# Tail of the attention units and entry of the feed-forward part: another order of loads, splits, maxima and sums, in one block

### Which function is being tuned?

```python
def fp4_quant_dequant(x):
    xb = x.reshape(shape[:-1] + (shape[-1] // BLOCK, BLOCK))
    scale = jnp.maximum(jnp.max(jnp.abs(xb), axis=-1, keepdims=True) / 6.0, 1e-12)
    xn = xb / scale
    return (_GRID[jnp.searchsorted(_MID, jnp.abs(xn))] * jnp.sign(xn) * scale).reshape(shape)
...
x = x + attention(layernorm(x), ctx, ctx, wq, bq, wk, bk, wv, bv, wo, bo)   # softmax(q k / sqrt(32)) v, 16 heads
y = layernorm(x)
h = silu(fp4(y) @ fp4(w_gate).T) * (fp4(y) @ fp4(w_up).T)                   # 1408 wide
x = x + fp4(h) @ fp4(w_down).T
```

### What does the change do?

- In unit g = 1 of the last batch GpSimd, not VectorE, makes the low part of the output weights, ahead of its scaling of the attention rows; ScalarE makes their high part one piece later and issues their load.
- The SyncE queue loads the sums before the attention rows, stores and reloads the reciprocals before the maxima are stacked, and loads the first two groups of feed-forward weights at the start of unit g = 1, not at its end. After unit g = 2's products it loads the second tile's attention rows before it stacks the maxima.
- In unit g = 2 of the last batch one maximum stands in each slot until they are used up, and the turned maxima come one head earlier. In the last unit the four pieces of the second output projection stand at slots 3 to 6, not 5 to 8.
- In the last unit GpSimd adds the sums of two heads and VectorE those of the other two (before: three and one). GpSimd scales the second tile's attention before it computes the ratios of the first tile's y.
- Attention and feed-forward part are one block: the meeting of the engines between them goes, and semaphores on the last products and the last stored attention take its place. The store of the last attention stands behind the loads of weights.
- In step 0 VectorE, ScalarE and TensorE have another order: the residual and layer norm come before the quantisation codes of h, the four groups of down weights are split between other pieces of work on VectorE, and TensorE starts the down products with the groups that are ready, ahead of turning y. The down weights are laid out by chunk of their inner dimension for that.

```diff
...
-LAST_SLOTS = {2: (1, 2, 3, 4), 3: (5, 6, 7, 8, 11)}
+LAST_SLOTS = {2: (1, 2, 3, 4), 3: (3, 4, 5, 6, 11)}
...
         for c in range(NCH // 2):
-            if c < 2 - h % 2:
+            if c < 2 - h % 2 or last and g == 2:
                 main += maxima[:1]
...
             main.append(("scores", h, c))
-            if (h, c) == (HG - 1, 1) and next_unit:
+            if (h, c) == ((HG - 2, 1) if last and g == 2 else (HG - 1, 1)) and next_unit:
                 main.append(("turn",))
...
-                sp.wait_ge(ctx_lo_ready, ctx_lo_count(B - 1, KC - 1))
-                sp.dma_start(s.wo_raw, woT.rearrange("(c p) n -> p c n", p=P)).then_inc(s.wo_loaded, 16)
-                sp.dma_start(s.bv[:, :], bv).then_inc(s.bv_loaded, 16)
-
...
                     sp.wait_ge(att_stored[k], 64 * (B - 1))
+                sp.dma_start(recips[:, :], sums_s[:, 0:EARLY_SUMS].rearrange(
+                    "h (s q) -> h s q", s=HEAD_ROWS)).then_inc(sums_in, 16)
                 sp.dma_start(s.att_lo[:, :, :].bitcast(F32), att_s[:, 0:P].rearrange(
                     "(c p) q -> p c q", p=P)).then_inc(s.att_in, 16)
-                sp.dma_start(recips[:, :], sums_s[:, 0:EARLY_SUMS].rearrange(
-                    "h (s q) -> h s q", s=HEAD_ROWS)).then_inc(sums_in, 16)
+                sp.dma_start(s.bv[:, :], bv).then_inc(s.bv_loaded, 16)
...
+
+            def load_early_weights(first_group, end_group):
+
+                sp.wait_ge(v_ready, NCH * B)
+                for k in range(first_group, end_group):
+                    first, end = W_GROUPS[k]
+                    sp.dma_start(s.early_items(first, end).bitcast(F32),
+                                 w_s[first:end].rearrange("n p c q -> p n c q")).then_inc(s.w_loaded[k], 16)
...
-
-                    sp.wait_ge(v_ready, NCH * B)
-                    for k in range(EARLY_GROUPS):
-                        first, end = W_GROUPS[k]
-                        sp.dma_start(s.early_items(first, end).bitcast(F32),
-                                     w_s[first:end].rearrange("n p c q -> p n c q")
-                                     ).then_inc(s.w_loaded[k], 16)
+                    load_early_weights(2, EARLY_GROUPS)
                 elif g == 2:
...
                         load_early()
+                    elif last and g == 1:
+                        load_early_weights(0, 2)
                     for n, k in enumerate(k for kind, k in plans[g, last][1] if kind == "T"):
...
                         store_recips()
+                        load_late(0)
+                    elif last and g == 2:
+                        load_late(2)
                     if not (last and g == G - 1):
...
+
+            def output_weights_lo(c):
+
+                pool.wait_ge(wo_hi_ready, c + 1)
+                nc.gpsimd.tensor_tensor(s.wo_lo[:, c, :], s.wo_raw[:, c, :], s.wo_hi[:, c, :].bitcast(F32),
+                                        ALU.subtract).then_inc(wo_lo_ready, 1)
...
                     if last and g == 1:
+                        for c in range(KC):
+                            output_weights_lo(c)
                         pool.wait_ge(s.bv_loaded, 16)
...
                     elif last:
+                        add_bias(nc, pool, s, 1)
+                        scale_att(nc, pool, s, 1)
                         quant.ratios(pool, Y_ITEM, 0, s.y, D)
-                        scale_att(nc, pool, s, 1)
                     pool.wait_ge(pv_done, b * G + g)
-                    for h in range(HG - 1 if last and g == G - 1 else HG):
+                    for h in range(HG // 2 if last and g == G - 1 else HG):
                         pair_sums(b, g, h)
...
                             quant.values(pool, Y_ITEM, 0, s.y, D)
-                            add_bias(nc, pool, s, 1)
...
+
+            def load_output_weights():
+
+                act.wait_ge(ctx_lo_ready, ctx_lo_count(B - 1, KC - 1))
+                act.dma_start(s.wo_raw, woT.rearrange("(c p) n -> p c n", p=P)).then_inc(s.wo_loaded, 16)
...
                                                  ACT.Exp, scale=SCORE_SCALE).then_inc(probs_ready, 1)
-                            if last and g == G - 1 and (h, cp) == (0, 1):
+                            if last and g == G - 1 and (h, cp) == (0, 0):
+                                attention_hi(nc, act, s, 1)
+                            elif last and g == G - 1 and (h, cp) == (0, 1):
                                 quant.magnitudes(act, Y_ITEM, s.y, D)
-                            elif last and g == G - 1 and (h, cp) == (1, 1):
-                                attention_hi(nc, act, s, 1)
                             if g == 0 and cp == 0:
...
                                 ).then_inc(v_ready, 1)
-                                if last and 1 <= k <= KC:
-                                    output_weights_hi(k - 1)
+                                if last and 2 <= k:
+                                    output_weights_hi(k - 2)
                         elif op == "turn":
...
                 else:
-                    dve.wait_ge(last_added, 1)
+                    dve.wait_ge(last_added, h - HG // 2 + 1)
                     nc.vector.tensor_tensor(two, two, probs[:, h, 4 * SQ:6 * SQ], ALU.add
...
-
-            def output_weights_lo(c):
-
-                dve.wait_ge(wo_hi_ready, c + 1)
-                nc.vector.tensor_tensor(s.wo_lo[:, c, :], s.wo_raw[:, c, :], s.wo_hi[:, c, :].bitcast(F32),
-                                        ALU.subtract).then_inc(wo_lo_ready, 1)
...
                                           s.yT_lo[:, :, :])
-                            elif last and kind == "T":
-                                output_weights_lo(k)
                         elif op == "head" and last and (g, at[0]) == (0, 1):
...
                         elif op == "scores" and last and g == G - 1:
-                            if at == [0, 2]:
+                            if at == [0, 1]:
+                                attention_lo(nc, dve, s, 1)
+                            elif at == [0, 2]:
                                 quant.codes(dve, Y_ITEM, s.y, D)
-                            elif at == [1, 1]:
-                                attention_lo(nc, dve, s, 1)
-                                split_weights(0)
+                            elif at[0] == HG // 2 and at[1] > 0:
+                                last_sums(HG // 2, at[1] - 1)
                             elif at == [HG - 1, 1]:
-                                last_sums(0)
+                                last_sums(HG - 1, 0)
                         elif op == "scores" and g == 0 and at[1] == 1:
...
                         quant.scales(dve, Y_ITEM, 0, s.y, D)
+                        split_weights(0)
                     elif last and g == G - 1:
-                        last_sums(1)
+                        last_sums(HG - 1, 1)
                         split_weights(1)
...
                     if last and g == G - 1:
-                        pe.wait_ge(sums_ready, sums_count(b, g, HG - 2))
-                        pe.wait_ge(last_sum_ready, 1)
+                        pe.wait_ge(sums_ready, sums_count(b, g, HG // 2 - 1))
+                        pe.wait_ge(last_sum_ready, HG // 2)
                     else:
...
+            sp.wait_ge(s.pv_done, UNITS)
             for k in range(EARLY_GROUPS, GU_GROUPS):
                 load_weights(k)
+            sp.wait_ge(s.att_ready, UNITS)
+            g, cols = G - 1, slice((B - 1) * SQ, B * SQ)
+            sp.dma_start(att_s[g * P:(g + 1) * P, cols], s.att[:, g % 2, 0:SQ]).then_inc(s.att_stored[g % 2], 16)
+            sp.dma_start(sums_s[g * HG:(g + 1) * HG, cols], s.att[0:P:DK, g % 2, SQ:2 * SQ]
+                         ).then_inc(s.att_stored[g % 2], 16)
             for k in range(2):
...
+            def first_down(i, par):
+                weights_hi(range(GU_GROUPS, len(W_GROUPS)))
+                act.wait_ge(var_ready, i + 3)
+                nc.scalar.activation(s.std[:, :], s.mv[:, 1:2], ACT.Sqrt).then_inc(std_ready, 1)
+                quant.magnitudes(act, h_item(i), hbuf[:, par, :], FF)
+                silu(i, 0)
+                silu(i, 1)
+                h_hi(i, 0)
+                h_hi(i, 1)
+                quant.magnitudes(act, y_item(i), y[:, :], D)
+                silu(i, 2)
+                h_hi(i, 2)
+                attention_hi(nc, act, s, i + 3)
+                hi_of(y_group(i), y_bank(i), yT_hi[:, :, :])
+
...
                 if number(i) and i == 0:
-                    weights_hi(range(GU_GROUPS, GU_GROUPS + 2))
+                    first_down(i, par)
+                    return
                 if has_d(i):
...
             split_weights(range(2, EARLY_GROUPS))
+            dve.wait_ge(s.pv_done, UNITS)
+
+            def first_down(i, par):
+                dve.wait_ge(h_ready, i * 3 + 3)
+                quant.scales(dve, h_item(i), 0, hbuf[:, par, :], FF)
+                residual(nc, dve, s, i + 2, o_bank)
```

(89 more changed lines are left out.)

### Where does the old version spend its time?

The page is one execution under the profiler, slowest core; times in us unless marked ns, Lnnn a source line. Parts: engine busy times, 40 slices in busy tenths (PEclk is TensorE's granted clock), DMA queues, the critical chain, the costliest instruction groups (busy, mean ns, idle before and its releaser), DMA issues. The chain is left out here.

```text
span 1084.2 us, 21132 instructions
## 1 busy us (share of the span) xinstructions
PE 1042.2 (96%) x7196; PEld 880.2 (81%) x7196; DVE 725.1 (67%) x1082; ACT 510.5 (47%) x934; POOL 560.7 (52%) x438
## 2 busy tenths in 40 slices
PE   6979999999999999999999988789999999999998
PEld 6978888888888888888888865677888888888887
DVE  7938667667667676576675764797666666666654
ACT  4533654655646546556465555643333333333321
POOL 3332765765747656657476576555344444444431
PEclk9998999999999999999999997899999999999999
DMA  9686365265373562653635625431111111111000
GB/s 274 215 228 156 83 179 160 73 173 144 103 204 90 160 177 62 171 143 114 179 116 145 181 84 204 129 130 59 59 59 59 58 58 58 57 59 58 21 20 20
DMA packets 92861, 127.97 MB, mean 118 GB/s; under 512 B 13584, under 2 KB 52880, under 8 KB 92816
## 3 DMA queue, kind: packets, MB, share of 16 engines
q1 hardware_dynamic: 91984, 126.34, 40.5%
q10 hardware_dynamic: 832, 1.04, 0.4%
HBM read 63.26 MB, written 26.97 MB: 83 GB/s over the span
## 5 line engine op out<-in xcount | busy, mean ns | idle before, releaser
L1131 DVE TENSOR_REDUCE mx<-max_banks 112x1 f32<-112x752 f32 x256 | 231.8, 934 | 99.1 <-PE max_banks L1259 99.1
L1060 ACT ACTIVATE probs<-score_bank 125x448 f32<-125x448 f32 x384 | 203.6, 542 | 84.4 <-PE score_bank L1280 81.0
L946 POOL TENSOR_TENSOR half_sum<-probs 125x448 f32<-125x448 f32 x95 | 111.2, 1171 | 74.5 <-ACT probs L1060 73.7
L950 POOL TENSOR_TENSOR half_sum<-half_sum,probs 125x448 f32<-125x448 f32 x95 | 111.0, 1169 | 8.9
L281 POOL TENSOR_TENSOR code_h<-raw_buf,ninv_h 128x1408 f32<-128x1408 f32 (+2 forms) x16 | 38.1, 2383 | 113.8 <-DVE ninv_h L272 113.8
L229 PE MATMUL side_bank<-ctx_buf,early_w 128*128 128x376 f32 (+1 forms) x256 | 89.4, 349 | 2.1 <-PEq L326 1.8
L231 PE MATMUL side_bank<-ctx_buf,early_w 128*128 128x376 f32 (+1 forms) x256 | 86.5, 338 | 0.0
L230 PE MATMUL side_bank<-ctx_buf,early_w 128*128 128x376 f32 (+1 forms) x256 | 86.5, 338 | 0.0
L229 PE MATMUL side_bank<-early_w,ctx_buf 128*125 128x512 f32 (+1 forms) x200 | 81.0, 405 | 2.4 <-DVE att_lo L171 2.4
L1425 PE MATMUL side_bank<-probs,v_sb 125*32 125x224 f32 x1536 | 81.5, 362 | 0.0
L230 PE MATMUL side_bank<-early_w,ctx_buf 128*125 128x512 f32 (+1 forms) x200 | 79.5, 398 | 0.0
(11 more groups left out here) (171 smaller groups left out, 2678.3 us busy)
## 6 DMA issues: line engine op xcount, KB each, us to landing
raw_buf<-ctxT SPq DMA_DIRECT2D x8, 1500.0 KB, 7.0
late_kstack<-kT_hi SPq DMA_DIRECT2D x128, 93.8 KB, 2.2
ks_buf<-kT_hi SPq DMA_DIRECT2D x124, 93.8 KB, 3.2
qstack<-q_s SPq DMA_DIRECT2D x96, 112.0 KB, 2.5
wt<-w_items SPq DMA_DIRECT2D x8, 1024.0 KB, 6.4
w_s<-w_T SPq DMA_DIRECT2D x32, 256.0 KB, 2.1
late_kstack<-kT_lo SPq DMA_DIRECT2D x64, 93.8 KB, 2.2
ks_buf<-kT_lo SPq DMA_DIRECT2D x62, 93.8 KB, 3.1
```

Of the source, the lines that this page charges most:

```text
L946: nc.gpsimd.tensor_tensor(two, probs[:, h, 0:2 * SQ], probs[:, h, 2 * SQ:4 * SQ], ALU.add).then_inc(pool_added, 1)
L950: nc.gpsimd.tensor_tensor(two, two, probs[:, h, 4 * SQ:6 * SQ], ALU.add).then_inc(sums_ready, 1)
L1060: nc.scalar.activation(probs[:, h, 2 * cp * SQ:2 * (cp + 1) * SQ], score_banks[(HALF * h + cp) % 2][0:CH, 0:2 * SQ], ACT.Exp, scale=SCORE_ ...
L1131: nc.vector.reduce_max(mx[:, 2 * h + t:2 * h + t + 1], max_banks[0:QT, t, :, 0:KH], AX.XY).then_inc(max_ready, 1)
```

### What were the times without the change?

| | value |
|---|---|
| time, median of 3 | 1084.44 us (1082.92 to 1084.47) |
| the profiled execution | 1086.04 us, span 1084.2 us |
| TensorE matmul busy | 1042.2 us, 96% of the span |
| VectorE busy | 725.1 us, 67% |
| ScalarE busy | 510.5 us, 47% |
| GpSimd busy | 560.7 us, 52% |
| mean granted TensorE clock | 0.981 |

### Did it help?

The edit hardly moved the run time (-0.45%).

| | before | after |
|---|---|---|
| median | 1084.44 us (13 runs, 1079.87 to 1086.02) | 1077.54 us (13 runs, 1076.43 to 1082.06) |
| ratio after / before | | 0.9955, 95% interval 0.9941 to 0.9968 |
| span of the profiled execution | 1084.2 us | 1075.3 us |
| mean granted TensorE clock | 0.981 | 0.987 |

By the ratio the change makes the kernel faster by 0.45%, 3.5 to 6.4 us by the interval, 4.9 us in the middle. The two medians lie 6.9 us apart and the two means 5.4 us; the gain is taken from the ratio here, since it comes with an interval, but it is not known to a microsecond. The forecast was about 9.5 us.

The account below looks back on a forecast made before the run. The prediction took TensorE, busy for 96% of the span, to bound the kernel. Its terms, 3.5 + 3 + 4 - 1, made about 9.5 us, or 1075 us, 8 times in 10 between 1069 and 1081.

Parts of the forecast that it names:

- second output projection: Last attention unit: 2.4 us wait for the attention rows' low part and 1.6 us clock loss; claimed 3.5 us gained.
- entry of the feed-forward part: Entry of the second block: 2.5 us waiting and 1.0 us clock loss, 0.5 us remaining; claimed 3 us gained.
- step 0: Before h is turned: 2.0 us waiting and 2.2 us lost to a clock of 0.55; claimed about 4 us gained.
- late weights: TensorE comes earlier to weights whose loads already run at 355 GB/s; new waits were to cost 1 us.
- wait of 4.9 us for GpSimd's sums in unit 1: Unit 1: GpSimd gets four more pieces, 5.1 us, mostly taken in by 2.9 us idle time; nothing gained.
- 1.6 us counted for the clock: Second output projection: first products ran at a clock of 0.67 for 5 us, a loss of 1.6 us.
- 1 us of the clock: Entry of the second block: a clock of 0.80 over 5 us, counted as 1.0 us.

### Why was the prediction half right?

The prediction said 1075 us (1069 to 1081), faster. The kernel took 1077.54 us, within the range, and 0.45% less by the ratio. But the gain was 4.9 us by the ratio where 9.5 were forecast. By stage the forecast counted 3.5 us for the second output projection, 3 for the entry of the feed-forward part, 4 for step 0, and 1 off for late weights. The profiles show 0.4 us for the projection's unit, 1.85 for the entry, 1.8 for step 0 together with the step behind it, and nothing lost to late weights; and 1.2 us more in the three units ahead of the projection's, for which nothing had been counted. So the time lies inside the range although all three gains came out too small, the projection's above all; a cost that did not come and a small gain that was not foreseen made up for part of it.

- **The wait of 4.9 us for GpSimd's sums in unit 1 was to cost as much as before (0 us).** For that engine this was about right, but the kernel got another wait there. GpSimd's four more pieces took 5.0 us and were largely taken in. With the first weights loaded late again the wait for the sums was 4.2 us, and with VectorE's pieces gone all its sums in the unit but one took 1.1 us, where three had taken 1.6 to 2.4. But the change also issues 2 MB of weight loads ahead of stores whose buffers ScalarE needs again, and the first store took 7.9 us to land where its median is 2.1. TensorE waited 5.7 us for exponentials in the middle of unit 1, and by the end of the unit GpSimd had caught up, so the sums were no longer waited for. The prediction had looked for weights that come late, and not for what their loads hold up behind them. It costs little here, because the two waits hide each other. With the late loads and the low parts of the output weights on VectorE again, so that both causes were gone, units 1 and 2 took 32.8 us, against 37.5 with the change and 38.2 before; of this gain the next unit gave back 2.6 us, for rows of x that came late.
- **The second output projection was to come in time, 3.5 us.** This step failed. Its unit gained 0.4 us and the projection still waited 2.2 us. The attention rows were scaled earlier, as forecast, but the diff puts VectorE's split of the first weights (2.3 us) ahead of their low part, and the prediction overlooked that line. With the split behind it the wait was 0.2 us; yet the unit became only 0.9 us shorter, as the exponentials behind the scaled rows set the rest. So even rightly ordered the term was too large by more than half. The 1.6 us counted for the clock did not come either: over this unit the clock rose from 0.80 to 0.90, but TensorE's busy time fell only from 12.6 to 12.3 us, since much of that time is waiting.
- **The entry of the feed-forward part, 3 us: 2 for the meeting and 1 for the clock.** The first half was right: from the last sums to the first gate and up product 0.66 us after, 2.51 before, 1.85 us gained. The clock came too, 1.00 over the next stretch where it had been 0.91, but nothing of it was kept: from the first such product to step 0's output projection both kernels took 18.00 us. There TensorE is not what binds. The chain begins at ScalarE's first high parts of the weights and goes over VectorE's splits to the gated values, and TensorE waited for these 1.9 us where it had waited 0.3:

```profile
688.03 4.49 DVE L218 TENSOR_TENSOR early_w<-early_w,late_hi 128x2048 fp32r<-128x2048 f32 x2 [1.52 <-ACT late_hi L1685]
```

```profile
699.58 0.44 PE L230 MATMUL gu_banks<-ks_buf,ctx_buf 128*128 128x384 f32 x1 [1.86 <-DVE raw_buf L1763]
```

- **One microsecond was taken off for late weights.** In the changed kernel no engine waited for a load of feed-forward weights. That this term and the 1 us of the clock cancel out, as the two equal lengths of 18.00 us do, is luck.
- **Step 0, 4 us.** That the weights' low parts held up the step was seen rightly, and both halves of the term came: 2.2 us of waits and 2.8 us of busy time at the full clock. Step 0 became 5.0 us shorter. But the step after it became 3.2 us longer, which the forecast did not count: turning y behind all down products keeps VectorE waiting 2.5 us, and behind that stands the first link of the next tile's quantisation. With the order of step 0 put back alone both stretches returned to their old lengths (35.4 and 27.4 us) and the kernel took 1079.06 us; with y turned ahead of the last third of the down products the second stretch fell from 30.6 to 28.4 us and the kernel took 1074.86 us.
- **The change of plan in unit 2 was not priced**, and needed no price: with the old plan unit 2 took 15.8 us and with the new one 16.0 to 16.6. Its 2.4 us less than before go with the clock, 0.79 over the unit where it had been 0.69: the long wait moved from the end of unit 1 to its middle, and unit 1 runs at the lower clock in its place.

The main cause of the measured outcome: step 0's new order (1.8 us net: 5.0 less and 3.2 more, both shown by undoing it), the meeting that went (1.85 us, read from the traces; it was not put back alone), and 1.6 us in the attention units. Of these, 0.5 us is a wait for a row of maxima that went from unit 0, and 0.7 us is the sum of units 1 and 2, where one wait of 4.9 us was exchanged for one of 5.7 us; that is less than the 1.4 us by which these two units vary between executions of the same work. The other moves of the change (the earlier reciprocals, the sums shared two and two, the scaling ahead of the ratios) were not undone one by one. The gain expected in the rest went into waits that stood right behind the ones removed.

### What carries over to other kernels?

When a transfer is moved forward in a queue, look at what now stands behind it, a store that frees a buffer above all, and follow that buffer to the engine that wants it again; here a small store took 7.9 us behind large loads and 2.1 otherwise. A wait removed is worth only the distance to the next one: here the sums on GpSimd, the stores, and the scaled rows stood within a few microseconds of each other, and each undoing showed the next. Compare such stretches only between profiles with the same granted clock: here it alone moved two units by 1.4 us. In a software pipeline, price a reordered step over the step after it too, because what is put last in one step is often what the next one starts from.

### What did the runs show of the hardware?

A wait can cost twice, and the second part is paid where the wait ends: behind 5.7 us without a product TensorE's granted clock was 0.50 for the next 4 us, and behind the wait of 4.9 us it was 0.50 for 3.4 us. Behind the wait of 2.7 us (1.98 us of products in the 4 us before) it stayed at 1.00 in the run with the late loads and the low parts on VectorE:

```profile
643.00:647.00 4.00, 1.98 (x44) 1.07 (x36) 2.34 (x4) 0.04 (x1) 3.86 (x3) 1.00 0.65 184
647.00:651.00 4.00, 3.34 (x29) 2.59 (x30) 1.82 (x3) 1.09 (x2) 1.89 (x2) 1.00 0.73 246
```

It is not a matter of the wait alone. The gap of 2.5 us at the old meeting was followed by nine products at the low clock, most of them 0.43 us behind the one before, where at full speed it is 0.23 us. And one and the same wait of 1.86 us at the entry was followed by a clock of 0.65 in the kernel with y turned earlier, where the entry then took 19.53 us, and by 1.00 in the changed kernel, where it took 18.00:

```profile
698.00:702.00 4.00, 4.00 (x17) 4.00 (x16) 3.83 (x4) 1.12 (x2) 3.29 (x4) 0.65 0.97 361
```

```profile
700.00:704.00 4.00, 4.00 (x25) 3.96 (x24) 3.71 (x4) 1.01 (x2) 3.30 (x4) 1.00 1.00 379
```

So the same program can come out 1.5 us longer or shorter in one stretch by the clock alone.

An elementwise piece of GpSimd with operands in SBUF (the on-chip memory) is stretched by one of VectorE's beside it. VectorE's 2.28 us piece of two SBUF inputs ran beside GpSimd's ratios in unit 3 and these took 3.03 us; with that piece moved away, 1.06 us, and then the values of y, beside which it now ran, took 3.04 us. The changed kernel:

```profile
670.28 3.03 POOL L282 TENSOR_TENSOR code_w<-wt,ninv_w 128x512 f32<-128x512 f32 x1
```

and with the piece moved:

```profile
673.79 1.06 POOL L282 TENSOR_TENSOR code_w<-wt,ninv_w 128x512 f32<-128x512 f32 x1
...
678.59 3.04 POOL L306 TENSOR_TENSOR wt<-code_w,scale_w 128x512 f32<-128x512 f32 x1 [0.63 <-DVE code_w L299]
```

VectorE's piece took 2.28 us in both places, and two of its size took 4.49 us with GpSimd idle, so it was not stretched itself. The Trainium skill, in "GPSIMD Engine Reference", section "Key points", says that GpSimd shares its SBUF interfaces with VectorE and that instructions with two SBUF inputs contend for them. The 3.03 and 1.06 us agree with it.
